# Redoing the opening of a fused patch-embedding, attention and feed-forward kernel

**Profile.** The page is one execution under the profiler, slowest core; times in us unless marked ns, Lnnn a source line. Parts: engine busy times, 40 slices in busy tenths (PEclk is TensorE's granted clock), DMA queues, the critical chain, the costliest instruction groups (busy, mean ns, idle before and its releaser), DMA issues.

```text
span 142.6 us, 3007 instructions
## 1 busy us (share of the span) xinstructions
PE 131.1 (92%) x950; PEld 83.0 (58%) x950; DVE 73.0 (51%) x272; ACT 61.8 (43%) x192; POOL 40.3 (28%) x94
## 2 busy tenths in 40 slices
PE   6799999999999998699999349999999999999993
PEld 2264656775578554365546123497455559987782
DVE  0578879944579570989582081724752103431031
ACT  0405425553266392887666070733547230223500
POOL 8665271000000050864662070711840000300000
PEclk9999999999999999999999955999999999999999
DMA  5999910016768949567992800000000000000001
GB/s 129 278 271 312 278 47 0 0 43 187 204 178 247 341 90 336 168 170 195 282 305 47 286 0 5 0 2 5 0 0 7 0 0 5 0 28 28 0 28 41
DMA packets 12787, 16.19 MB, mean 114 GB/s; under 512 B 1257, under 2 KB 11593, under 8 KB 12772
## 3 DMA queue, kind: packets, MB, share of 16 engines
q1 hardware_dynamic: 12180, 15.39, 37.1%
q10 hardware_dynamic: 592, 0.61, 1.7%
HBM read 9.97 MB, written 6.03 MB: 112 GB/s over the span
## 4 chain that ended last, share of the span: by engine, by line
PE 60%; DMA 21%; ACT 5%; DVE 4%; POOL 3%; issue 3%; SPq 1%; ACTq 1%; DVEq 0%
PE psum L1004 9%; DMA att<-skew 8%; PE psum L874 8%; DMA skew<-tpos 7%; PE psum L888 6%; PE psum L988 6%; PE psum L1014 6%; PE psum L972 5%; DMA posw<-in_wpos 5%; ACT att L540 3%; PE psum L977 2%; PE psum L932 2%; PE psum L806 2%; PE psum L948 2%; PE psum L866 2%
## 5 line engine op out<-in xcount | busy, mean ns | idle before, releaser
L540 ACT ACTIVATE att<-att,nmax 128x288 f32<-128x288 f32 x36 | 18.9, 526 | 21.6 <-DVE nmax L706 21.3
L511 POOL TENSOR_SCALAR att<-att,rsum 128x256 f32<-128x256 f32 (+1 forms) x36 | 17.3, 482 | 28.8 <-DVE rsum L652 28.8
L706 DVE CUSTOM_DVE_ANT_0 att<-psum,att 128x288 f32<-128x288 f32 x36 | 15.8, 449 | 12.8 <-DMA att<-skew 9.3
L948 PE MATMUL psum<-idf,att 128*128 128x128 f32 x72 | 13.7, 293 | 5.8 <-POOL att L511 4.4
L508 POOL TENSOR_SCALAR textw<-att,rsum 128x32 f32<-128x32 f32 x32 | 9.3, 291 | 28.4 <-DVE rsum L652 28.4
L948 PEld LDWEIGHTS psum<-idf,att 128*128 128x128 f32 x72 | 8.3, 144 | 13.2 <-issue 6.7
L972 PE MATMUL psum<-attT,v 128*32 128x288 f32 x192 | 15.1, 434 | 0.4 <-ACT xnT L549 0.3
L1004 PE MATMUL psum<-xnT,w_s 96*128 96x256 f32 (+1 forms) x48 | 13.0, 414 | 0.0
L888 PE MATMUL psum<-wv_s,xnT 96*128 96x384 f32 (+2 forms) x32 | 12.5, 519 | 0.0
L375 DVE COPY tpos<-psum 128x303 f32<-128x303 f32 x21 | 9.5, 467 | 4.6 <-PE psum L919 4.6
L478 POOL TENSOR_TENSOR rstd<-vareps,neghalf 128x2 f32<-128x2 f32 (+2 forms) x5 | 3.9, 775 | 26.3 <-DVE vareps L632 23.8
(11 more groups left out here) (132 smaller groups left out, 208.8 us busy)
## 6 DMA issues: line engine op xcount, KB each, us to landing
skew<-tpos SPq DMA_DIRECT2D x36, 151.5 KB, 3.5
att<-skew SPq DMA_DIRECT2D x4, 1152.0 KB, 6.1
w_s<-in_w SPq DMA_DIRECT2D x2, 576.0 KB, 13.5
wv_s<-in_wv SPq DMA_DIRECT2D x1, 576.0 KB, 7.8
wo_s<-in_wout SPq DMA_DIRECT2D x1, 576.0 KB, 11.5
att<-skew SPq DMA_DIRECT2D x8, 72.0 KB, 2.0
wqT_s<-in_wqT SPq DMA_DIRECT2D x1, 386.0 KB, 4.8
wq_s<-in_wq SPq DMA_DIRECT2D x1, 384.0 KB, 8.3
```

Source lines behind the costliest of these rows:

```text
L511: nc.gpsimd.tensor_scalar(e, e, rsum[:, g:g + 1], 1.0, ALU.mult, ALU.mult).then_inc(weights_done, 1)
L540: nc.scalar.activation(e, e, ACT.Exp, bias=nmax[:, g:g + 1], scale=-1.0, accum_out=esum[:, g:g + 1]).then_inc(exp_done, 1)
L706: last = nc.vector.tensor_tensor_reduce(e, bank[:, 0:N], e, -1.0, BIG, ALU.add, ALU.min, nmax[:, g:g + 1])
L948: last = nc.tensor.transpose(bank[:, j * TP:(j + 1) * TP], e[:, j * TP:(j + 1) * TP], idf[:])
```

**Timings so far.**

| | value |
|---|---|
| median of 3 runs | 144.28 (142.72 to 145.14) |
| the profiled execution | 144.36, its span 142.6 |
| busy over the span | PE 131.1 (92%), PEld 83.0, DVE 73.0 (51%), ACT 61.8, POOL 40.3 |
| chain that ended last | PE 60%, DMA 21%, ACT 5%, DVE 4%, POOL 3%, issue 3% |
| 0 to 9 us | PE busy 6.73, DVE 3.51, ACT 1.49, POOL 5.74 |
| 9 to 14.5 us | PE busy 5.48, DVE 4.89, ACT 2.04, POOL 3.42 |
| 14.5 to 24 us | PE busy 9.50, DVE 7.92, ACT 4.06, POOL 4.25 |
| 24 to 42 us | PE busy 18.00, DVE 11.85, ACT 8.37, POOL 0 |
| granted PE clock | 1.00 in each of these four stretches |

**Task.**

```python
def fake_quant(v):
    s = jnp.maximum(jnp.max(jnp.abs(v)), 1e-08) / QMAX
    return jnp.round(jnp.clip(v / s, -QMAX, QMAX)) * s
...
    xq = fake_quant(x)
    wq = fake_quant(w)
    xp = xq.reshape(B, C, gh, P, gw, P)
    out = jnp.einsum('bcxpyq,dcpq->bxyd', xp, wq)
    out = out + b
...
    h = _L0_tok_ref(x, L0_tok_w, L0_tok_b)
    h = jnp.concatenate([h, txt], axis=1)
    h = h + attention(_layernorm(h))   # softmax(q.k + shifted q.(pos @ Wpos)) v, then Wout and bout
    h = h + ffn(_layernorm(h))         # gelu(h @ w1 + b1) @ w2
```

**Modification.** The matmul that gathers the magnitudes now writes all 128 partitions, so every partition forms the scales for itself, and the item "scale" with its matmul goes. Quantising is one multiply and add on VectorE (after which the low 16 bits of each word are the integer) and one clip of these integers into bf16, also on VectorE; ScalarE has no part in it. The list of items takes token tiles 1 and 2 with their transposes and last value halves first, and the text and token tiles 3 and 4 behind them. The zeros in v and qz are written by VectorE at the start. The text's load moves from ScalarE's DMA queue to SP's, its norm from GpSimd to VectorE. Of the 20 matmuls that keep TensorE busy, 13 remain.

```diff
-WARM = {("peak",): 9, ("scale",): 3, ("tok", 1): 6, ("vt", 0): 2}
+WARM = {("peak",): 9, ("posg",): 2, ("tok", 1): 2}
...
     add("peak", eng="V")
-    add("scale", eng="V")
     add("posg", eng="A")
-    for n in range(1, 1 + 2 * B):
+    for n in (1, 2):
+        add("tok", n, eng="V")
+    add("wa", eng="A")
+    for n in (1, 2):
+        add("xnT", n, eng="A")
+    for n in (1, 2):
+        add("v", n, VH - 1, eng="V")
+    for n in (3, 4):
         add("tok", n, eng="V")
     add("xnT", 0, eng="A")
     add("vt", 0, eng="A")
-    add("wa", eng="A")
-    for n in (1, 2):
-        add("xnT", n, eng="A")
     add("vt", 1, eng="V")
     add("ta", eng="V")
-    for n in (1, 2):
-        add("v", n, VH - 1, eng="V")
     for n in (3, 4):
...
+        low = early[0:KP, 0:KT * BP + KT * D].bitcast(I16).rearrange("p (n two) -> p n two", two=2)[:, :, 0]
+        x_low = low[:, 0:KT * BP].rearrange("p (k n) -> p k n", k=KT)
+        w_low = low[:, KT * BP:].rearrange("p (k n) -> p k n", k=KT)
...
-        zero_order = ["gpos", "bias", "h", "a3", "mask", "v", "qz"]
-        norm_order = [(1, n) for n in range(1, NTILES)] + [(2, n) for n in (1, 2, 3, 4, 0)]
-
-        root_ranges = [(0, 1), (1, 3), (3, NTILES), (1, 3), (0, NTILES)]
+        zero_order = ["gpos", "bias", "h", "a3", "mask"]
+        norm_order = [(1, n) for n in (1, 2, 0, 3, 4)] + [(2, n) for n in (1, 2, 3, 4, 0)]
+
+        root_ranges = [(1, 3), (0, 1), (3, NTILES), (1, 3), (0, NTILES)]
+
+        a_order = [key[0] if kind == "v" else 0 for kind, key, _ in items if kind == "ta" or (kind == "v" and key[1] == VH - 1)]
...
+            sp.dma_start(h[0:B * NT, 0, :], txt.rearrange("b n d -> (b n) d")).then_inc(ld["txt"], 16)
...
-            root(0)
-            pool.wait_ge(rstd_ready, 1)
-            nc.gpsimd.tensor_scalar(xn[:, 0, :], h[:, 0, :], meanvar[:, 0, 0:1], rstd[:, 0:1],
-                                    ALU.subtract, ALU.mult).then_inc(text_normed, 1)
-            nc.gpsimd.memset(v[:].rearrange("p (b j) n -> p b j n", j=JT)[:, :, 2, :], 0.0).then_inc(zeroed, 1)
-            wait_zeroed(pool, "v")
-            nc.gpsimd.memset(qz[:], 0.0).then_inc(zeroed, 1)
-            wait_zeroed(pool, "qz")
-            root(1)
-            root(2)
-            pool.wait_ge(rstd_ready, 3)
+            pool.wait_ge(neghalf_set, 1)
+            for nth in range(3):
+                root(nth)
...
-            act.dma_start(h[0:B * NT, 0, :], txt.rearrange("b n d -> (b n) d")).then_inc(ld["txt"], 16)
...
-            act.wait_ge(x_shifted, 1)
-            nc.scalar.activation(w8, wf, ACT.Copy, bias=-ROUND).then_inc(x_rounded, 1)
-            for b in range(B):
-                act.wait_ge(x_shifted, 2 + b)
-                nc.scalar.activation(x8[:, :, b * NP:(b + 1) * NP], xf[:, :, b * NP:(b + 1) * NP], ACT.Copy,
-                                     bias=-ROUND).then_inc(x_rounded, 1)
...
+            nc.vector.memset(v[:].rearrange("p (b j) n -> p b j n", j=JT)[:, :, 2, :], 0.0).then_inc(v_zeroed, 1)
+            nc.vector.memset(qz[:], 0.0).then_inc(qz_zeroed, 1)
...
+            pieces = [(wf, w_low, w8, 1)]
+            for b in range(B):
+                cs = slice(b * NP, (b + 1) * NP)
+                pieces.append((xf[:, :, cs], x_low[:, :, cs], x8[:, :, cs], 0))
+
+            def divide_round(n):
+                part, _, _, of = pieces[n]
+                nc.vector.tensor_scalar(part, part, scales[0:KP, 4 + of:5 + of], ROUND, ALU.mult,
+                                        ALU.add).then_inc(x_rounded, 1)
+
+            def clip(n):
+                _, integers, part8, _ = pieces[n]
+                dve.wait_ge(x_rounded, n + 1)
+                nc.vector.tensor_scalar(part8, integers, QMAX, -QMAX, ALU.min, ALU.max).then_inc(x_clipped, 1)
...
-                    last = nc.vector.tensor_reduce(srow[:, 0:2], bank[0:1, 0:2 * KP].rearrange("p (s n) -> p s n", s=2),
+                    last = nc.vector.tensor_reduce(scales[:, 0:2], bank[:, 0:2 * KP].rearrange("p (s n) -> p s n", s=2),
                                                    AX_X, ALU.max)
-                elif kind == "scale":
-                    last = nc.vector.tensor_copy(scales[:], bank[:, 0:3])
...
-                    nc.vector.tensor_scalar(srow[:, 2:4], srow[:, 0:2], 1e-8, 1.0 / QMAX, ALU.max,
+                    nc.vector.tensor_scalar(scales[:, 2:4], scales[:, 0:2], 1e-8, 1.0 / QMAX, ALU.max,
                                             ALU.mult).then_inc(scale_found, 1)
                     dve.wait_ge(scale_found, 1)
-                    nc.vector.tensor_tensor(srow[:, 6:7], srow[:, 2:3], srow[:, 3:4], ALU.mult).then_inc(scale_found, 1)
-                    nc.vector.reciprocal(srow[:, 4:6], srow[:, 2:4]).then_inc(scale_found, 1)
-
-                    dve.wait_ge(ln_step, ln[0])
-                    ln_done(nc.vector.bn_aggr(meanvar[:, 0, :], stats[:, 0, :]))
-                    nc.vector.tensor_scalar(vareps[:, 0:1], meanvar[:, 0:1, 1], EPS, None, ALU.add).then_inc(var_ready, 1)
-                elif kind == "scale":
-                    wait_emptied(dve, "scale")
-                    pieces = [(wf, 1)] + [(xf[:, :, b * NP:(b + 1) * NP], 0) for b in range(B)]
-
-                    def divide(src, s):
-                        nc.vector.tensor_scalar(src, src, scales[0:KP, s:s + 1], QMAX, ALU.mult,
-                                                ALU.min).then_inc(x_scaled, 1)
-
-                    def shift(n):
-                        dve.wait_ge(x_scaled, n + 1)
-                        src = pieces[n][0]
-                        nc.vector.tensor_scalar(src, src, -QMAX, ROUND, ALU.max, ALU.add).then_inc(x_shifted, 1)
-
-                    divide(*pieces[0])
-                    divide(*pieces[1])
-                    shift(0)
-                    shift(1)
-                    divide(*pieces[2])
-                    shift(2)
+                    nc.vector.reciprocal(scales[:, 4:6], scales[:, 2:4]).then_inc(scale_found, 1)
+                    dve.wait_ge(scale_found, 2)
+                    divide_round(0)
+                    divide_round(1)
+                    clip(0)
+                    clip(1)
+                    nc.vector.tensor_tensor(scales[:, 6:7], scales[:, 2:3], scales[:, 3:4],
+                                            ALU.mult).then_inc(scale_found, 1)
+                    divide_round(2)
+                    dve.wait_ge(scale_found, 3)
                 elif kind == "tok" and key[0] == 2:
                     wait_emptied(dve, "tok", 2)
-                    moments(1, (1, 2))
+                    moments((1, 2))
+                    clip(2)
+                    dve.wait_ge(ld["txt"], 16)
+                    wait_zeroed(dve, "h")
+                    moments((0,))
+                    normalise(0, (1, 2))
+                    normalise(1, (0,))
                 elif kind == "tok" and key[0] == NTILES - 1:
                     wait_emptied(dve, "tok", NTILES - 1)
-                    normalise(1, (1, 2))
-                    moments(2, (3, 4))
+                    moments((3, 4))
                     normalise(2, (3, 4))
...
-                        last = nc.tensor.matmul(bank[0:1, n * KP:(n + 1) * KP], peaks[:, 2 + n:3 + n], idf[0:KP, 0:KP],
+                        last = nc.tensor.matmul(bank[:, n * KP:(n + 1) * KP],
+                                                peaks[:, 2 + n:3 + n].broadcast_to([KP, TP]), idf[0:KP, 0:KP],
...
-                elif kind == "scale":
-
-                    pe.wait_ge(ones_set, 1)
-                    pe.wait_ge(scale_found, 3)
-                    last = nc.tensor.matmul(bank[:, 0:3], ones[:], srow[:, 4:7], start=True, stop=True)
...
-                    pe.wait_ge(x_rounded, 2 + b)
+                    pe.wait_ge(x_clipped, 2 + b)
...
-                    pe.wait_ge(a_step, 3 * n + 3)
+                    pe.wait_ge(a_step, 3 * a_order.index(n) + 3)
```

More of the change, by code:

```diff
@@ L7 @@
 BF16 = mybir.dt.bfloat16
+I16 = mybir.dt.int16
 ALU = mybir.AluOpType
@@ L192, in early_fusion_kernel @@
         act_dummy = sb("act_dummy", [1, 1])
-        ones = sb("ones", [1, TP])
         peaks = sb("peaks", [KP, 4])
-        srow = sb("srow", [1, 8])
-        scales = sb("scales", [TP, 3])
+        scales = sb("scales", [TP, 7])
         tokb = sb("tokb", [TP, D])
@@ L261, in early_fusion_kernel @@
         scale_found = sem("scale_found")
-        x_scaled = sem("x_scaled")
-        x_shifted = sem("x_shifted")
         x_rounded = sem("x_rounded")
+        x_clipped = sem("x_clipped")
         warm_set = sem("warm_set")
@@ L268, in early_fusion_kernel @@
         mask_cast = sem("mask_cast")
-        ones_set = sem("ones_set")
+        neghalf_set = sem("neghalf_set")
         ln_step = sem("ln_step")
@@ L272, in early_fusion_kernel @@
         rstd_ready = sem("rstd_ready")
-        text_normed = sem("text_normed")
+        v_zeroed = sem("v_zeroed")
+        qz_zeroed = sem("qz_zeroed")
         xn_ready = sem("xn_ready")
@@ L306, in wait_normed @@
```

(41 more changed lines are left out.)

**Effect.** The changed kernel takes 150.41 us (median of 4, 150.12 to 152.91) against 144.57 us (142.72 to 145.14). It is slower by 5.8 us. The profiled execution took 150.48 us, with a span of 148.7.

What follows compares the result with a forecast made beforehand. It took TensorE's ordered stream, busy 18.00 of 18 us from 24 to 42 us, as the bound. 19.4 + 7.7 = 27.1 us against 23.66 for aT: loss 3.4 less 0.4, about 3 us, giving 147.2 us, range 144.0 to 149.0.

Steps and rivals of the forecast that it cites:

- the opening's own gain: Before the first attention tile: first token drain at about 11.4 us instead of 13.83, v products 2.9 us earlier.
- the chain on VectorE: After the second v product, VectorE's drains, statistics, normalising, text copies and splits in sequence: 7.7 us, ending at 27.1 us.
- the other side that the forecast named: VectorE drains faster, the 2.9 us gain survives in part, tile 0's aT starts before 23.66; about 143 us.
- 3.4, less 0.4: Loss at tile 0's transpose aT: 3.4 us, less some 0.4 if posw lands earlier; about 3 us, 2%.
- the v products' 3.33 us: The two v products on TensorE keep their old length, 3.33 us, running at about 16.1 to 19.4 us.
- run out of work three times: TensorE idles behind the wait for tiles 1 and 2, behind tiles 3 and 4, and at aT.
- One to one to the end: A shift of TensorE's stream near 24 us should reach the kernel's end almost one to one.

**Why the prediction was right in direction and too small: it left out TensorE's clock.**

The main cause of the slowdown is TensorE's clock, which stands at half its rate up to 20.1 us and again from 26.9 to 33.8 us in the changed kernel, and only up to 13.9 us in the kernel before: 5.0 of the 7.5 us by which its position products come late. The rest is the new order. The forecast was slower by some 3 us, at 147.2; the kernel took 150.4, 5.8 more than before. The step that failed is the one that carried TensorE's durations over from the kernel before: the loss was added up from waits alone, with every product at its old length.

- **Right: the opening's own gain.** The first token drain was forecast at 11.4 us and came at 11.16 (13.83 before); the two v products were forecast to start at 16.1 and started at 15.58 (18.98 before).
- **Right: the chain on VectorE.** From the end of the v products to the last split of the text's coefficients, 7.7 us were forecast; it was 7.6 (21.13 to 28.72), and 7.6 again with TensorE at full rate (18.09 to 25.69). The transpose that needs these splits waited for them: VectorE's last split released it, as forecast, so the other side that the forecast named (VectorE quick enough for the transpose to start before 23.66) did not come. With TensorE kept busy in every gap this order could have begun the transpose at 25.7 us at the earliest, 2.0 later than before; by the subtraction below the order's share is 2.5. The forecast had 3.4, less 0.4.
- **Wrong: the v products' 3.33 us and all later durations of TensorE were carried over from a stretch that ran at full rate.** In the changed one the eight v products took 5.55 us (2.2 more), the four transposes ahead of them 1.09 for 0.62 (0.5 more), and from the first transpose of coefficients to the first position product it took 6.79 us for 4.49 (2.3 more): 5.0 together. The prediction saw that TensorE would run out of work three times, and counted only the waits, not what they and 7 missing keep-busy matmuls do to the rate behind them. By its own sum the first position product would have come 3.4 us late; it came 7.5 late.
- **Shown by leaving the computation alone.** The kernel before, with only its keep-busy matmuls cut from 20 to the 13 of the change and placed as there, took 151.3 us (149.3 to 152.4), against 147.25 untouched (143.1 to 153.1) and 151.4 for the changed kernel on the same chip. Its clock from 9 to 24 us was 0.50, the v products took 6.45 us, and the first position product came 6.5 us later than in the kernel before. That loss is as large as the whole change's, with nothing of the new order in it, so the costs of clock and order do not simply add (4.0 alone, 1.8 with the clock repaired, 4.1 together).
- **Shown from the other side.** The changed kernel with 28 more keep-busy matmuls in its gaps had a clock of 1.00 from 9 to 36 us; the v products took 3.30 us and the first position product came at 30.97 us, 4.7 earlier than in the changed kernel and 2.8 later than before. It took 149.0 us, 2.4 less than the changed kernel beside it, though it does more work; and 1.8 more than the kernel before. So at the end of the kernel the clock of the opening is worth somewhat over half of the loss (2.4 of 4.1 us by medians, 3.9 of 7.4 by the lowest times), less than its two thirds at the first position product.
- **The order is not needed for the loss, nor is repairing it enough.** With the old order put back into the changed kernel, and its 13 keep-busy matmuls left, it took 148.9 us where before took 145.8, at a clock of 0.56 from 9 to 24 us. With the old order and 19 keep-busy matmuls the one execution that was traced ran at full rate from 13.5 us and took 143.2 us; the three others took 148.2 to 151.8, so 19 did not make the time sure. With one of the text's drains taken off VectorE, in the new order, nothing was gained (152.1 us): the transpose then stood behind a query product at half rate, 1.92 us for 1.14.
- **One to one to the end: nearly.** The delay of 7.5 us at the first position product was 8.6 at the end of the first image's transfers (65.5 for 56.9) and 6.1 at the end of the kernel, since the last stretch had a clock of 1.00 where before had 0.94 (58.6 us for 60.5). Where such late half-rate stretches fall, nothing in the forecast told; that they shortened the loss here is luck.

The Trainium skill, in "TensorE: Matmul & The Clock Gate", section "What's actually happening", says that the array's clock is either full or half, by how busy it has been shortly before. This case agrees: products of 456 columns followed each other at 0.38 us or at 0.76 and the recorded clock of stretches at one rate was 1.00 or 0.50. The same page, section "Seeing it yourself", warns that the recorded clock events are not always reliable. No event on record here is shown to be wrong: where the changed kernel's first profile shows 1.00 over products at 0.76 us, up to 20 us, the trace holds no event at all.

What stays open: how the 5.0 us divide between the missing keep-busy matmuls and the idle time that the new order makes. Up to 20 us and more, 13 of them gave half rate in the old order as in the new one; behind 24 us it is the idle time, 2.0 us at its longest, for filling it there brought the stretch from the coefficients' transpose to the first position product from 6.79 back to 4.50 us. Executions of the kernel before, with all its 20, ranged from 142.9 to 153.1 us in the later jobs; none of these was traced, so whether some of them lost the clock too is open, and with it how surely 20 keep it. What the rest of the change is worth with the order of before and the clock kept rests on one execution, 143.2 us, no better than the lowest of before (142.7).

**What to carry to other kernels.**

Matmuls that only keep TensorE busy can set the speed of the critical path: when a change makes the opening shorter or reorders it, place them anew and compare the duration of one known product, here 3.33 us for eight, before anything else is judged. When an order is changed so that one engine reaches a product earlier, follow what the draining engine has to do between that product and the next item that needs its result; here 3.4 us of headway met 7.6 us of queue on VectorE. Durations read from a trace at full clock did not hold once idle places had grown and keep-busy matmuls were gone; forecast both rates then.

**What the runs showed of the hardware that was not expected.**

- Seven keep-busy matmuls fewer (nine taken out, two put in elsewhere), some 3 us of work at the 0.43 us that one takes at half rate, made the kernel 4.0 us slower (151.3 against 147.25, medians) with the computation untouched.
- In one profile the granted clock read 1.00 over a stretch in which the same products took twice their time (0.76 us against 0.38), because the trace's first clock event came only at 20.1 us; in the second profile of the same kernel events began at 3.8 us, the column read 0.60 for the opening and the products took 6.29 us in all.
- The rate was lost behind short idle times: the changed kernel's TensorE was busy 2.52 of 4.8 us from 24 us on, idle 2.0 us at the longest, and its clock stood at half from 26.9 to 33.8 us.
- VectorE's clip of 96x512 integers, read from the low half of each word, took 0.42 us, no more than a pass over as many whole f32 words when GpSimd was idle (0.42 us); beside GpSimd's work two f32 passes (96x384 and 96x512) had taken 2.12 us, and with GpSimd idle the two integer passes of these sizes took 0.68.
- The matmul of the maxima onto 128 partitions took 0.66 us at full rate and 1.14 at half; the 7.54 us at which VectorE read them is 0.3 later than the 7.22 of before. The matmul that it made superfluous had cost 1.2 us from the reciprocal's start to the copied scales (7.85 to 9.04).
